# Making, storing and loading the cross mask rows at an earlier place in a decoder layer

**Trace summary.** The page is one execution under the profiler, slowest core; times in us unless marked ns, Lnnn a source line. Parts: engine busy times, 40 slices in busy tenths (PEclk is TensorE's granted clock), DMA queues, the critical chain, the costliest instruction groups (busy, mean ns, idle before and its releaser), DMA issues.

```text
span 387.9 us, 6638 instructions
## 1 busy us (share of the span) xinstructions
PE 317.4 (82%) x2516; PEld 203.9 (53%) x2535; DVE 239.2 (62%) x495; ACT 145.6 (38%) x234; POOL 102.4 (26%) x122
## 2 busy tenths in 40 slices
PE   2849787695669898999798799997874879979986
PEld 1746364452324465787333357873323647646875
DVE  6648446398756668678826657588366446542755
ACT  1122561343356434322485242224751223355221
POOL 5573423333120321463102102431010011200322
PEclk9995999999889999899999689999996869999999
DMA  7172814643665000745300003403000200000000
GB/s 230 30 184 61 205 43 85 185 166 85 181 160 167 3 2 17 212 114 140 93 4 3 2 2 113 135 15 96 4 0 2 98 13 3 3 29 3 0 15 14
DMA packets 30827, 28.27 MB, mean 73 GB/s; under 512 B 5932, under 2 KB 28172, under 8 KB 30668
## 3 DMA queue, kind: packets, MB, share of 16 engines
q1 hardware_dynamic: 28246, 26.83, 24.8%
q10 hardware_dynamic: 2550, 1.02, 1.1%
HBM read 13.63 MB, written 1.34 MB: 39 GB/s over the span
## 4 chain that ended last, share of the span: by engine, by line
PE 55%; DVE 13%; ACT 9%; SPq 8%; issue 7%; DMA 6%; POOL 2%; DVEq 0%; POOLq 0%
PE ps L958 16%; PE ps L992 7%; PE ps L873 5%; DVE max L1831 5%; ACT prob L1311 4%; PE ps L620 4%; PE ps L808 3%; PE ps L851 3%; SPq L463 3%; PE ps L664 2%; PE ps L705 2%; SPq L441 2%; PE ps L692 2%; PE ps L660 2%; PE ps L688 1%
## 5 line engine op out<-in xcount | busy, mean ns | idle before, releaser
L1831 DVE TENSOR_REDUCE max<-ps 128x4 f32<-128x1024 f32 x64 | 77.3, 1220 | 36.4 <-PE ps L808 36.3
L1311 ACT ACTIVATE prob<-ps 128x1024 f32<-128x1024 f32 x64 | 63.8, 1026 | 50.4 <-PE ps L851 50.2
L958 PE MATMUL ps<-xn1T,w_sb 128*128 128x256 f32 (+1 forms) x360 | 75.6, 357 | 4.7 <-DVE u L1890 2.5
L958 PEld LDWEIGHTS ps<-xn1T,w_sb 128*128 128x128 f32 x360 | 60.9, 200 | 14.7 <-DVE u L1890 3.3
L1573 POOL TENSOR_TENSOR u_times_u<-u 128x256 f32<-128x256 f32 (+1 forms) x45 | 29.4, 652 | 100.0 <-DVE u L1890 59.5
L992 PE MATMUL ps<-w_sb,hT 128*128 128x256 f32 x144 | 39.8, 395 | 4.3 <-DVE hT L1899 4.3
L873 PE MATMUL ps<-prob,v 128*32 128x256 f32 x512 | 38.8, 391 | 4.2 <-ACT prob L1311 4.0
L1769 DVE TENSOR_REDUCE max<-ps 128x4 f32<-128x512 f32 x32 | 21.5, 687 | 18.9 <-PE ps L664 18.9
L1347 ACT ACTIVATE tanh_u<-u 128x256 f32<-128x256 f32 (+1 forms) x45 | 16.6, 372 | 42.2 <-DVE u L1890 37.6
L1284 ACT ACTIVATE prob<-ps 128x512 f32<-128x512 f32 x32 | 19.0, 598 | 34.2 <-PE ps L692 34.2
L1890 DVE TENSOR_TENSOR u<-ps,g_bc 128x512 f32<-128x512 f32 (+1 forms) x40 | 23.2, 579 | 13.4 <-PE ps L958 8.5
(11 more groups left out here) (142 smaller groups left out, 462.7 us busy)
## 6 DMA issues: line engine op xcount, KB each, us to landing
g_bc<-d_gates SPq DMA_DIRECT2D x12, 256.0 KB, 3.9
stack_q<-parts SPq DMA_DIRECT2D x18, 128.0 KB, 2.4
stack_1q<-parts SPq DMA_DIRECT2D x18, 128.0 KB, 2.5
stack_1k<-parts SPq DMA_DIRECT2D x18, 128.0 KB, 2.4
stack_k<-parts SPq DMA_DIRECT2D x15, 128.0 KB, 2.6
stack_0k<-parts SPq DMA_DIRECT2D x12, 128.0 KB, 3.1
stack_0q<-parts SPq DMA_DIRECT2D x12, 128.0 KB, 2.5
w_sb<-in_w SPq DMA_DIRECT2D x1, 1536.0 KB, 8.0
```

The source lines that it names most:

```text
L958: mm = pe.matmul(ps[:, banks_of(i, batches).up[n % 2], D * w + cols.start:D * w + cols.stop], w13_sb[:, e, k, w, :], xn3T[:, k, cols], sta ...
L1311: act.activation(prob[:, 2 * (u % 4):2 * (u % 4) + 2, :], ps[:, bank:bank + 2, :], ACT.Exp).then_inc(exp2, 1)
L1831: v.tensor_reduce(max2[:, a].rearrange("p t (j u) -> p j t u", j=2)[:, :, :, u], ps[:, bank:bank + 2, :].rearrange("p j (t s) -> p j t s", ...
```

**Timings so far.**

| what | value |
| --- | --- |
| median of 3 runs | 389.99 us (389.38 to 390.11) |
| span of the profiled execution | 387.9 us |
| TensorE matmul busy | 317.4 us (82%) |
| VectorE busy | 239.2 us (62%) |
| ScalarE busy | 145.6 us (38%) |
| GpSimd busy | 102.4 us (26%) |
| chain that ended last | TensorE 55%, VectorE 13%, ScalarE 9%, SyncE's queue 8%, DMA 6% |

**Reference program.**

```python
x = x + self_attention(layernorm(x))          # 16 heads of 16, rotary, causal window
x = x + cross_attention(layernorm(x), ctx_2048, mask, mask, ...)
x = x + experts(layernorm(x))                 # top 2 of 8 experts and a shared one

# cross attention, 16 heads of 8, over 256 positions
dot = jnp.einsum('bhdt,bhds->bhts', q, k) / math.sqrt(HEAD_DIM)
mask = target_mask[:, :, :, None] * source_mask[:, :, None, :]
dot = mask * dot - (1.0 - mask) * NEG
amap = jax.nn.softmax(dot, axis=-1) * mask
```

**Patch.** The chain of ten on VectorE moves from behind the first pair's self maxima and cross biases to ahead of the first self maximum. On ScalarE two of the copies move ahead of the cast `self_high(1)` and three between it and `self_mid(1)`. On SyncE the loads of the mask rows change places with the load of x. No instruction is added or removed.

```diff
@@ SyncE
             mask_rows_store()
+            sp.wait_ge(mrow_st, 16 * 4)
+            cross_mask_rows(0)
             sp.wait_ge(x1_ready, 1)
             load_x(2)
-            sp.wait_ge(mrow_st, 16 * 4)
-            cross_mask_rows(0)
             for c in range(3):
                 cross_part(0, 0, c)
@@ ScalarE
+            act.wait_ge(mrow_chain, 10)
+            for r in (2, 3):
+                act.copy(mrow_q[:, 3 * r:3 * r + 3, :], mrow_q[:, 3:6, :]).then_inc(mrow_copies, 1)
             self_high(1)
+            for c in range(3):
+                src = mrow_q[:, c:c + 1, :]
+                act.copy(mrow_k[:, 3 + 3 * c:6 + 3 * c, :], src.broadcast_to([B, 3, D])).then_inc(mrow_copies, 1)
             self_mid(1)
...
             self_out_turned(0, 0)
-            act.wait_ge(mrow_chain, 10)
-            for r in (2, 3):
-                act.copy(mrow_q[:, 3 * r:3 * r + 3, :], mrow_q[:, 3:6, :]).then_inc(mrow_copies, 1)
-            for c in range(3):
-                src = mrow_q[:, c:c + 1, :]
-                act.copy(mrow_k[:, 3 + 3 * c:6 + 3 * c, :], src.broadcast_to([B, 3, D])).then_inc(mrow_copies, 1)
-                if c == 0:
-                    self_out_turned(0, 1)
+            self_out_turned(0, 1)
             cross_high(0, 0)
@@ VectorE
                 self_rope(1, n)
+            mask_rows()
             for c in range(8):
                 self_max(0, c)
...
             cross_value_bias(0)
-            mask_rows()
             for a in range(2):
                 self_normalise(0, a)
```

**After the run.** The kernel needs nearly the same time, 0.44% more.

Side by side in 20 runs each, the kernel before took 388.92 us (median) and the changed one 389.88 us; the ratio is 1.0044, 95% interval 1.0023 to 1.0065. A second set of runs gave 1.0073 (1.0027 to 1.0119). The change makes the kernel slower by about half a per cent. Ratios leave out runs far above a kernel's fastest (4 and 7 of 12 in the last two kernels of this document) and medians are over all runs, so the two need not agree.

A forecast was written before the change was run, and what follows sets the result against it. The prediction took a chain through SyncE's issue queue (late mask-row stores, loads, query parts' issues) to bound the kernel where the change acts; 389.99 less TensorE's 0.81 us idle gave 389.2, predicted 389.1 us, range 388.1 to 390.1.

The forecast's parts named there:

- the sum: Whole kernel: 389.99 us less TensorE's 0.81 us of idle time gives 389.2; 389.1 us was predicted.
- The chain fits into the wait for the first self stack: VectorE before the first self maximum: ten operations of 3.91 us just fit a 4.11 us wait ending at 29.26.
- the self chain does not move: Self attention's work that feeds TensorE before the first cross scores: keeps its times; GpSimd's low part ends at 67.74 us.
- the other side: Chain slower beside GpSimd, or copies and later x load delay self chain over 1.5 us: about 390.8 us; slower, chance 0.11.
- The chain of waits from there passes lateness on to the end: From the first cross scores on: VectorE, SyncE and later stages shift together, so 0.81 us come off the end's path.
- SyncE can store and load the mask rows before the query's parts exist: SyncE's queue: stores at about 48.6 us instead of 56.54, the query's last issue at about 68.4 instead of 72.64.
- The gain is only TensorE's 0.81 us of idle time before the first cross scores, not the 4.2 us of the loads: TensorE before the first cross scores at 75.83: loads land some 4.2 us earlier, but only 0.81 us of idle goes.
- ScalarE's copies fit into its waits: ScalarE: two copies fit 8.32 us of idle time before the cast at 32.63; the other three run behind it.

The follow-up runs named there:

- the last two kernels of this document: 20 busy TensorE matmuls added ahead of the first self scores, in the kernel before and with GpSimd's fill moved: ratios 0.9947 and 0.9911 to the kernel before.

**Why the prediction was wrong.**

The main cause of the measured slowdown is that the first self maximum is late, because the moved chain of ten takes 6.33 us instead of 3.91: two of its operations, 0.28 us each where they stood before, take 1.23 and 1.86 us beside GpSimd's second multiplication with the sine table (its sine) and its fill of a stack with ones. TensorE then stands for 1.92 us. With the chain moved alone the kernel was 0.51% slower (0.19 to 0.84), and with the whole change but GpSimd's fill moved some 13 us later, behind the self attention's low part, the loss was gone (0.00%, -0.30 to +0.31, and -0.08%, -0.36 to +0.20). The measured 389.88 us lies inside the range 388.1 to 390.1 by luck: the sum began at 389.99, and the kernel before measured 388.92 beside the changed one.

- **The chain fits into the wait for the first self stack (3.91 us into 4.11).** This is the step that failed, and the term that was mis-sized. The 3.91 us were read where GpSimd was idle for nearly all of the chain; at the new place, from 23.6 to 28.0 us, GpSimd is busy throughout, and the chain took 6.33 us. The second operation and the cast behind it, with one source each, ended only 0.13 and 0.15 us behind GpSimd's running instruction. With them went the step that the self chain does not move: GpSimd's low part of the first query ended at 70.25 us in place of 67.74, part of that by a lower granted clock at 44 to 50 us in that profile. The row that was quoted for the chain's old place held a hint: its first operation took 0.55 us and ended at 40.08, just behind a GpSimd instruction that ended at 39.93; in a second profile of the same kernel it took 0.84 us and ended at 39.50, behind 39.36. The prediction named this as the other side (the chain slower beside GpSimd, about 390.8 us) and gave a slower kernel a chance of 0.11, without pricing it from the rows of GpSimd.
- **The chain of waits from there passes lateness on to the end.** This was taken for granted and is right: idle work on VectorE that held up the first maximum, with no port in play, cost 0.60% (0.29 to 0.92), with TensorE standing for 1.53 us.
- **SyncE can store and load the mask rows before the query's parts exist.** Right. The stores went out at 50.21 in place of 56.54 us, and the parts' issues follow GpSimd's low part.
- **The gain is only TensorE's 0.81 us of idle time before the first cross scores, not the 4.2 us of the loads.** Half right: the wait is gone, and from the third pair's transposes to the first cross scores it takes 5.46 us in a kernel with SyncE's new order and the chain at its old place, against 6.33 and 6.05 us in two profiles before. But the first cross scores start no earlier for it (76.72 us against 75.83 and 76.07), since TensorE comes to the transposes later, for a reason that is open. At the end no gain was resolved: that kernel measured 0.08% (-0.18 to +0.33) and 0.03% (-0.30 to +0.36) under before, and 0.81 us are 0.21%.
- **ScalarE's copies fit into its waits.** Right. The three copies between the casts end at 37.21 us, and the cast behind them could start only at 37.27, when GpSimd's subtraction (35.15 + 2.12) was done. What was late on ScalarE in that stretch was so by VectorE, through its product that the first cast waits for.
- **The clock was not in the sum.** The changed kernel's runs had a mean granted clock of 0.935 (32 runs), those of the kernel before 0.941 (163 runs), and over the changed kernel's runs time and clock go together at about 2.1 us for each 0.01. The changed kernel ran more often at a mean clock of 0.930 or less, in 14 of 32 runs against 18 of 163, and among these runs the two kernels' medians are level (392.4 and 392.3 us). So the measured difference goes with how often the clock was low, and with the fill moved that was rare again (2 of 24). Whether the late maximum brings the low clock is not shown. With idle work on VectorE in front of the maximum the runs cost as much at a mean clock of 0.9405 and 2 of 12 were low, while with the chain at its old place and the copies on VectorE, where no maximum is late, 5 of 24 were low. Filling TensorE's wait at 39 to 42 us with matmuls did not bring the clock back.

**What to carry to other kernels.**

Before moving VectorE work into a gap, read GpSimd's row for the same stretch: the duration of an operation is that of its old place. Here a scalar operation or cast with one source in SBUF, or an operation with two beside a GpSimd instruction that reads, ended only behind GpSimd's running instruction (1.23 to 1.86 us in place of 0.28 or 0.41); maxima did not wait. When the collision can't be avoided on VectorE, look whether GpSimd's instruction has slack: here a fill whose rows TensorE first reads some 40 us later could go elsewhere at no cost that these runs resolve. And an idle time before an instruction only bounds what an earlier input can bring (0.81 us of waiting went, and no gain was resolved), while lateness at a place without slack cost about its size (TensorE stood for 1.53 us, the median rose by 1.6).

**What was not expected of the hardware.**

- VectorE beside GpSimd: 8x256 operations of 0.28 us took 1.23 us beside GpSimd's sine (reads and writes) and 1.86 us beside its fill (writes only); with a second source 1.37 us beside the sine and 0.41 us beside the fill. Float32 maxima over one tensor kept their pace: three over 1536 elements a partition took 1.74 us each, the first beside the sine, the second beside the fill and the third when both were over, and the fill beside them took its 1.80 us. The Trainium skill, page "SBUF — State Buffer", section "Who interferes with whom", says of `tensor_reduce` on this chip that it never contends; the trace agrees.
- The Trainium skill, page "VectorE: DVE Perf Modes", section "What auto-detection actually checks", says that the engine takes a two-port mode if a single source and the destination are in SBUF with outermost non-unit dimensions both even or equal, for operations whose fast modes are enabled. The scalar operations and casts above fit that, by 1.23 and 1.86 us beside GpSimd and by 0.28 us for 256 elements against 0.41 us with two sources.
- The same kernel on one core spread by nearly 2% from run to run with the granted clock: the changed kernel took 387.8 us at a mean clock of 0.938 and 394.8 us at 0.922 in one set of runs.
